# Local attention layers: TensorE makes a slot's projection groups before it waits for the exponential

### What is the reference?

```python
def _layer(x, wqkv, qs, ksc, wo, ...):
    h = shift_token(x)
    q, k, v = jnp.split(h @ wqkv, 3, axis=-1)      # to heads
    q = l2norm(q) * qs;  k = l2norm(k) * ksc
    q, k = rotary_xpos(q, k)
    sim = einsum(8 * q, k)      # per window: keys of this one and the one before
    sim = where((i < j) | (i > j + 512) | (j == -1), -max, sim)
    o = einsum(softmax(sim), v)
    x = x + o @ wo
    ...                          # layer norm, gated feed-forward
```

### Which lines change?

In each slot of the local layers the loop over the slot's groups moves from behind the scores to ahead of the wait for the exponential. What is computed and the other engines' programs stay as they are.

```diff
     for n in range(LFIRST, NLG):
+        for g in LPLAN[l][n]:
+            tensor_local_group(k, e, v, l, g)
         if n >= 0:
             e.wait_ge(*k.s.prob.at("l", l, n))
         if 0 <= n + 2 < NLG:
             tensor_local_scores(k, e, v, l, n + 2)
-        for g in LPLAN[l][n]:
-            tensor_local_group(k, e, v, l, g)
         if n >= 2:
             tensor_local_context(k, e, v, l, n - 2)
```

### What does the profiler show before the change?

The page is one execution under the profiler, slowest core; times in us unless marked ns, Lnnn a source line. Parts: engine busy times, 40 slices in busy tenths (PEclk is TensorE's granted clock), DMA queues, the critical chain, the costliest instruction groups (busy, mean ns, idle before and its releaser), DMA issues.

```text
span 2179.4 us, 30845 instructions; the slowest of 8 cores (2169.7 to 2179.4 us)
## 1 busy us (share of the span) xinstructions
PE 1936.8 (89%) x10184; PEld 782.5 (36%) x10184; DVE 938.7 (43%) x1373; ACT 990.3 (45%) x1307; POOL 677.5 (31%) x765
## 2 busy tenths in 40 slices
PE   6899999988977867699999999878877999999994
PEld 3233333322322322244444444323222444444442
DVE  3555555554556666634212221245665341134213
ACT  0666767675356757463211221366664532222222
POOL 3343434331266566400000001266664001001101
PEclk9999999989988988799999999899899999999997
DMA  9041010111520110144544455310001448445942
GB/s 127 15 126 21 11 20 11 40 23 18 113 82 1 59 59 1 30 68 69 89 75 71 76 88 89 65 40 20 20 1 34 74 70 167 72 83 114 181 79 77
DMA packets 42873, 134.95 MB, mean 62 GB/s; under 512 B 5856, under 2 KB 10080, under 8 KB 40928
## 3 DMA queue, kind: packets, MB, share of 16 engines
q0 software_dynamic: 28496, 98.68, 26.9%
q1 hardware_dynamic: 14224, 34.30, 4.8%
HBM read 206.46 MB, written 16.78 MB: 102 GB/s over the span
## 4 chain that ended last, share of the span: by engine, by line
PE 75%; DVE 8%; issue 6%; ACT 5%; DMA 3%; POOL 1%; DVEq 0%; ACTq 0%; POOLq 0%
PE PS L877 13%; PE PS L865 13%; PE PS L866 13%; PE PS L771 6%; PE PS L728 5%; PE PS L670 4%; PE PS L706 3%; PE PS L790 2%; PE PS L676 2%; PE PS L777 2%; PE PS L836 2%; DMA HF<-xT 2%; PE PS L683 1%; DVE PS L1068 1%; PE PS L656 1%
## 5 line engine op out<-in xcount | busy, mean ns | idle before, releaser
L865 PE MATMUL PS<-HF,POOL 128*128 128x512 bf16 x1344 | 509.4, 379 | 2.3 <-DVE XT L1093 2.3
L866 PE MATMUL PS<-HF,POOL 128*128 128x512 bf16 x1344 | 508.7, 379 | 0.0
L1213 DVE SCALAR_TENSOR_TENSOR POOL<-PS,SMALL,POOL 128x512 bf16<-128x512 f32 (+1 forms) x176 | 132.1, 750 | 418.7 <-ACT POOL L1451 418.5
L1451 ACT ACTIVATE POOL<-PS,SMALL 128x512 f32<-128x512 f32 (+1 forms) x176 | 121.1, 688 | 399.8 <-PE PS L866 391.3
L877 PE MATMUL PS<-POOL 128*128 128x512 bf16 x1344 | 295.6, 379 | 2.4 <-DMA POOL<-w2P 2.4
L1275 ACT ACTIVATE SQT<-PS,DS 128x1024 bf16<-128x1024 f32 (+1 forms) x231 | 251.9, 1122 | 93.3 <-DVE PS L966 51.8
L1690 POOL DMA_DIRECT2D POOL<-w1P x88 | 47.0, 534 | 570.0 <-PE PS L866 517.1
L865 PEld LDWEIGHTS PS<-HF,POOL 128*128 128x128 bf16 x1344 | 130.2, 97 | 163.9 <-issue 3.7
L866 PEld LDWEIGHTS PS<-HF,POOL 128*128 128x128 bf16 x1344 | 130.9, 97 | 159.3
L877 PEld LDWEIGHTS PS<-POOL 128*128 128x128 bf16 x1344 | 129.0, 98 | 161.0 <-issue 9.2
L1656 POOL TENSOR_TENSOR SQT<-SQT,SMB 128x256 bf16<-128x256 bf16 (+1 forms) x144 | 144.0, 1002 | 127.3 <-ACT SQT L1323 126.9
(11 more groups left out here) (165 smaller groups left out, 2654.6 us busy)
## 6 DMA issues: line engine op xcount, KB each, us to landing
POOL<-w1P POOLq DMA_DIRECT2D x88, 512.0 KB, 5.4
POOL<-w2P POOLq DMA_DIRECT2D x32, 704.0 KB, 6.6
XT<-xT SPq DMA_DIRECT2D x4, 2048.0 KB, 14.8
POOL<-CSH SPq DMA_DIRECT2D x16, 512.0 KB, 3.6
x1spill<-XT SPq DMA_DIRECT2D x4, 2048.0 KB, 9.3
XT<-x1spill POOLq DMA_DIRECT2D x16, 512.0 KB, 10.9
outT<-XT SPq DMA_DIRECT2D x8, 1024.0 KB, 5.2
POOL<-wqkD POOLq DMA_DIRECT2D x8, 512.0 KB, 6.5
```

The lines of the kernel that those rows point to most:

```text
L865: e.matmul(a, w[:, c, 0, :], rhs, start=c == 0, stop=c == 7)
L866: mm = e.matmul(g, w[:, c, 1, :], rhs, start=c == 0, stop=c == 7)
L1213: e.scalar_tensor_tensor(k.MC[rows, kk, 512 * half:512 * half + 512], ffn_bank(k, th, i, 0)[0:aw], lnp(k, l, "b1a")[0:aw, kk:kk + 1], gelu ...
L1451: e.activation(gelu_slot(k, i)[0:aw], gate, AF.Gelu, bias=lnp(k, l, "b1g")[lo:lo + aw, i // 2:i // 2 + 1]).then_inc(*k.s.gelu.tick(l, th, i))
```

### How long did it take before?

| | before |
|---|---|
| time, median of 3 runs | 2180.16 us (2180.16 to 2184.47) |
| the profiled execution's own time | 2180.95 us |
| its span, slowest core | 2179.4 us |
| busy: TensorE / VectorE / ScalarE / GpSimd | 1936.8 / 938.7 / 990.3 / 677.5 us |
| share of TensorE in the chain that ended last | 75% |

### Faster or slower?

About level: a run takes 0.42% less time than it did.

The kernel takes 2172.8 us (median of 6 runs, 2170.84 to 2264.56), 8.7 us less than the 2181.49 us of before in the same comparison; the ratio is 0.9958 with a 95% interval of 0.9946 to 0.9971. Some executions of most kernels here, the one before among them, were several per cent longer because the cores of a die had a lower granted clock; the ratios leave those out.

What follows compares the result with a forecast made beforehand. No engine is full in the local layers; TensorE sets the pace and stands still between groups. 23 us of wait filled plus 4 us of matmul speed less 8 us given back: 19 us less, 2161 us, range 2140 to 2178 us.

Steps and rivals of the forecast that it cites:

- The wait for the exponential can be filled: TensorE before the scores, layers 0 and 1: groups placed first fill 45% of the 52.2 us wait, 23 us.
- Longer waits of the groups, and of the products that wait for masks, give back 8 us: TensorE, local layers: longer waits of groups and of products for masks take back 8 us of the gain.
- only wait earlier: Groups waiting for VectorE's rotation (16.3 and 14.8 us in layers 0 and 1) gain nothing, their wait merely comes earlier.
- strongest way to a slower kernel: Blocked groups hold the scores: 22 waits pass on 1.4 us each, 19 us filled; 12 us later, 2192 us; chance of slower 0.11.
- Scores after the groups rarely delay an exponential: ScalarE, layer 1: the previous slot's copies make the exponential late; it stood idle for scores only 3.9 us.
- 4 us from matmuls that stay at speed: TensorE, local layers: without the pause before them, groups' matmuls keep their pace, adding 4 us of gain.
- the slot that was read in the forecast: Timeline slot: 2.52 us wait for the exponential, then a query group in 3.55 us, the next in 1.90; 4.2 us to go.

### Why was the prediction right in direction and wrong in size?

The change lets TensorE make the matmul groups of a slot ahead of its wait for the exponential, and the scores behind them. The forecast was 2161 us, 19 us less than the 2180 us of before; the kernel took 2172.8 us, 8.7 us less than the 2181.5 us measured beside it. The gain comes from the slots whose groups are products (projections to queries, keys and values, output projection, sums): with groups first in those alone the kernel took 2162.8 us, and with groups first only in the slots with a rotation 2182.1 us, no gain. (In a rotation TensorE writes the turned half of a query or key to a PSUM bank, and two VectorE instructions read it.) The gain is small because the slots with the key's rotation give more than half of it back: with groups first everywhere but there the kernel took 2158.8 us.

The forecast's sum was 23 us filled, plus 4 us of faster matmuls, less 8 us given back. By the mean of the cores it came out as 45.9 us filled, 1.0 us of faster matmuls, 37.1 us given back and 1.5 us lost behind the second layer, which was not followed up.

- **The wait for the exponential can be filled: right, and more than forecast.** 23 of 52 us were to go. On the mean of the cores the wait before the scores fell from 59.2 to 13.3 us. What is left stands in slots that have no groups, as forecast.
- **Longer waits of the groups, and of the products that wait for masks, give back 8 us: this is the step that failed.** TensorE's other waits in the two layers rose by 37.1 us (idle time fell by only 8.8 us while the scores' wait fell by 45.9 us). The largest part is the wait for a PSUM bank that VectorE's rotation still holds, from 60.2 to 85.5 us on core 5. The sum treated the exponential's wait and the bank's as two waits behind each other. They ran at the same time, and TensorE, which works in order, showed only what the second added to the first. A query group that stood behind a wait of 2.5 us for the exponential had, once it came first, a bank wait of 1.5 us of its own.
- **Groups that are blocked "only wait earlier": wrong for one kind of slot, and the main cause of the small gain.** In the slots with the key's rotation a group finds its bank held, and the scores now stand behind it. With groups first in all slots but these the kernel took 2158.8 us; with them in too, 2172.8 us. By the ratios to the kernel before, 0.9898 and 0.9958, these slots gave back some 13 us of a gain of some 22 us. Only 4.6 us of it are idle time of TensorE; 8.2 us are matmuls that ran slower. When the bank was released after the rotation's first instruction instead of its second, slots with a rotation put ahead cost 1.2 us, not 10.0 us. That ties the cost to the held bank, but how the hold turns into slower matmuls is open: the release took nearly the same idle time off with the rotation slots ahead (8.9 us) and with the products alone ahead (8.5 us), and in the second kernel, which got no faster (2163.2 against 2162.8 us), 3.9 us came back as slower matmuls. The forecast had named a group blocked on VectorE that now holds the scores too as its strongest way to a slower kernel. The way was there, and took back some 60% of the gain, not all of it.
- **Scores after the groups rarely delay an exponential: right, but read from the wrong cause.** The forecast took ScalarE's 3.9 us of idle time before the exponential for waiting for scores. The row puts 3.8 us of it down to the products with the values: the exponential also waits until the product of four units before has read the tile that it writes, and that product stands behind the groups with or without the change. With the full change the idle time before the exponential rose from 10.6 to 14.2 us in all, on the slowest core of each execution, and 13.9 us of that were put down to these products.
- **4 us from matmuls that stay at speed: mis-sized.** Matmuls of the two layers took 1.0 us less together (476.0 against 477.0 us). In the slot that was read in the forecast it was right, 1.89 us in place of 3.55 us. But in layer 0 of core 5 the granted clock went from 0.86 to 0.85 of full speed. With the key's rotation slots left as they were it was 0.89, the time at 1.2 GHz in the two layers was 124.2 us and not 146.8 us, and their matmuls took 8.2 us less. Why these slots lead to more time at 1.2 GHz was not isolated; the timeline shows that the waits there are now in one piece (4.05 us, where it was 1.31 and 2.67 us with scores between), and that this is the link is only argued.

The range of 2140 to 2178 us held the time. That was in part luck: the wait filled and the wait given back were both far larger than forecast, and most of the two errors cancelled.

### What carries over to other kernels?

A wait that a profile names on an in-order engine may hide another that ran at the same time: before its length is counted as gain, look at what the instruction that is to fill it waits for, and take only the difference. Move work ahead of a wait where that work is ready, slot by slot; work that is itself blocked belongs behind the wait, so that what was ready can pass. Two fixes of waits that overlap have to be tried together: here one was worth 8.7 us, the earlier release of the bank nothing, and both 17 us. But see first whether the blocked work can stay where it was: that alone brought no less (2158.8 us, against 2164.4 us with both fixes).

### What did the runs show of the hardware?

VectorE's instruction that adds the two halves of the rotation took 748 ns on core 5 with one input in SBUF and one in PSUM, and 1001, 1009 and 1018 ns in the three kernels that put the second input into SBUF too, as bf16. The next instruction of the chain, whose two inputs were in SBUF in all kernels, also rose, from 830 ns in the kernel before to 938 ns with the earlier release alone. The Trainium skill says in "SBUF — State Buffer" (Who interferes with whom) that a VectorE instruction with two SBUF inputs contends with a GpSimd instruction that reads SBUF. The first rise agrees with it, as GpSimd was busy for 215 of layer 0's 340 us in the kernel before with the earlier release; that GpSimd is the cause was not isolated.
